# Closings and sorts a few ticks earlier, one more slot with rectified maxima, and the third key product ahead of the stage

**Profiler page.** How to read it: one execution, slowest core, us unless ns; L and a number is a source line. 1 busy time by engine, 2 the same in 40 slices (tenths; PEclk the granted TensorE clock), 3 DMA queues, 4 the chain that set the end, 5 groups by cost and what they waited for, 6 DMA issues and landing times.

```text
span 2023.1 us, 30454 instructions
## 1 busy us (share of the span) xinstructions
PE 1576.9 (78%) x7623; PEld 572.9 (28%) x7746; DVE 1455.7 (72%) x8751; ACT 1029.4 (51%) x1935; POOL 600.4 (30%) x1047
## 2 busy tenths in 40 slices
PE   2768997899998888888988788878787867856332
PEld 1422232233333232322332233223232212222111
DVE  3124745566668786678777877887778968899996
ACT  0001662454655665657676757676766654632211
POOL 5010011110121433224342434243423432344443
PEclk9995997999999998899989998999899987976565
DMA  1020211212204030313031302222020020000000
GB/s 42 21 47 27 43 23 46 49 33 58 48 20 82 21 41 6 55 43 71 1 60 42 70 1 42 50 49 43 27 35 32 12 50 6 27 1 11 1 12 11
DMA packets 42729, 68.73 MB, mean 34 GB/s; under 512 B 11092, under 2 KB 17720, under 8 KB 42552
## 3 DMA queue, kind: packets, MB, share of 16 engines
q1 hardware_dynamic: 42552, 66.77, 15.8%
HBM read 43.28 MB, written 22.94 MB: 33 GB/s over the span
## 4 chain that ended last, share of the span: by engine, by line
PE 49%; DVE 30%; ACT 8%; issue 7%; DMA 3%; SPq 2%; another core or an unknown queue 1%; POOL 0%; ACTq 0%; POOLq 0%; DVEq 0%
PE PS L1191 8%; PE PS L1219 7%; PE PS L1209 7%; PE PS L1272 6%; DVE simr L964 4%; DVE srt L969 4%; DVE candr L984 3%; PE PS L1148 3%; ACT P L800 3%; DVE candr L996 3%; DVE srt L958 3%; DVE rel L1020 2%; DMA part_scratch<-parts 2%; DVE top L978 2%; DVE mx L1023 2%
## 5 line engine op out<-in xcount | busy, mean ns | idle before, releaser
L800 ACT ACTIVATE P<-PS 128x512 f32<-128x512 f32 x1024 | 566.7, 595 | 139.2 <-PE PS L1209 108.8
L1209 PE MATMUL PS<-Qs,Ks 128*128 128x512 bf16 x908 | 358.1, 398 | 89.1 <-ACT P L800 86.3
L1191 PE MATMUL PS<-Ks,Qs 128*128 128x512 bf16 x698 | 281.0, 406 | 84.5 <-DVE mx L1020 41.5
L1023 DVE TENSOR_REDUCE mx<-PS 128x1 f32<-128x512 f32 x384 | 247.0, 684 | 136.1 <-PE PS L1191 112.3
L782 ACT ACTIVATE rel<-PS 128x512 f32<-128x512 f32 x320 | 191.3, 598 | 257.3 <-PE PS L1191 253.1
L1020 DVE CUSTOM_DVE_ANT_0 rel<-rel,PS 128x512 f32<-128x512 f32 x320 | 217.2, 679 | 113.6 <-PE PS L1191 75.5
L1219 PE MATMUL PS<-P,vt 128*32 128x512 f32 x2048 | 285.4, 631 | 0.4
L1209 PEld LDWEIGHTS PS<-Qs,Ks 128*128 128x128 bf16 x1024 | 103.5, 102 | 542.5 <-ACT P L800 414.1
L1148 PE MATMUL PS<-sim_w,TC 128*128 128x512 f32 x256 | 168.9, 748 | 58.7 <-ACT sim L755 53.7
L964 DVE MATCH_REPLACE8 simr<-srt,sim 128x64 f32<-128x64 f32 x1024 | 200.2, 208 | 0.0
L1191 PE MATMUL PS<-Kd,Qs 128*128 128x512 bf16 x319 | 128.2, 402 | 39.3 <-ACT P L800 20.1
(11 more groups left out here) (168 smaller groups left out, 2141.7 us busy)
## 6 DMA issues: line engine op xcount, KB each, us to landing
part_scratch<-parts SPq DMA_DIRECT2D x48, 256.0 KB, 2.2
Qs<-part_scratch SPq DMA_DIRECT2D x96, 128.0 KB
Ks<-part_scratch SPq DMA_DIRECT2D x96, 128.0 KB
xc<-in_x SPq DMA_DIRECT2D x8, 512.0 KB, 4.6
t_scratch<-T SPq DMA_DIRECT2D x8, 512.0 KB, 3.0
T_res<-t_scratch SPq DMA_DIRECT2D x8, 512.0 KB, 5.1
X_res<-in_x SPq DMA_DIRECT2D x8, 512.0 KB, 5.8
out_dram<-late SPq DMA_DIRECT2D x16, 256.0 KB, 2.0
```

Of the source, the lines that this page charges most:

```text
L800: act.activation(P[:, d % 2, n % HEADS, :], PS[:, ST[n % 2], :], ACT.Exp, scale=float(HD) ** -0.5).then_inc(p_ready, 1)
L1023: dve.tensor_reduce(mx[:, q % 2, row, kh:kh + 1], PS[:, MX[kh], :], AX.X, ALU.max).then_inc(mx_done, 1)
L1191: pe.matmul(PS[:, MX[kh], :], Qs[o % 2][:, h, q0:q0 + 128], keys_of, start=True, stop=True).then_inc(mx_ready, 1)
L1209: pe.matmul(PS[:, ST[n % 2], :], Ks[s][:, h, 128 * c:128 * c + 128], half_of(Qs[s][:, h, :], half), start=True, stop=True).then_inc(st_rea ...
```

**Timings so far.**

| | before |
|---|---|
| median of 3 runs | 2024.99 us (2021.5 to 2033.08) |
| profiled execution | 2024.92 us, span 2023.1 us |
| busy over the span | PE 78%, DVE 72%, ACT 51%, POOL 30% |
| 450 to 550 us, busy of 100 us | PE 94.56, DVE 63.75, ACT 54.10 |
| 700 to 1600 us, busy of 900 us | PE 758.55, DVE 708.66, ACT 588.22, POOL 315.47; granted clock 0.95 |
| 1814 to 2023 us, busy of 209 us | PE 87.49, DVE 187.40, ACT 42.71, POOL 89.74; granted clock 0.57 |
| line 1023, a reduction of 128 x 512 (DVE) | 684 ns each, x384 |
| line 782, a rectified tile of 128 x 512 (ACT) | 598 ns each, x320 |
| line 1020, the combined operation (DVE) | 679 ns each, x320 |

**Computes.**

```python
# block: cv1, then twice: conv 3x3, attention, 1x1 conv, added; then cv2 over all pieces
logits = einsum('bhdi,bhdj->bhij', q, k + r) * HD ** (-0.5)   # 1024 x 1024 for each head
out = einsum('bhij,bhdj->bhdi', softmax(logits), v)
x = x + cbs(concatenate(ys), cv2_w, cv2_bn)
# feed-forward part: 16 lists of 64 similarities for each pixel
sx, ix = top_k(sim[0], 16); sy, iy = top_k(sim[1], 16)
all_scores = sx[..., :, None] + sy[..., None, :]
scores, pk_idx = top_k(all_scores, 16)                        # 8 heads
h = softmax(scores) * gelu(x . down[pk_idx]);  t = t + h . up[pk_idx]
```

**Modification.** One more attention has rectified maxima (the sixth, ordinal 5). The closings move from ticks 73, 105, 137, 169, 201, 217, 255 and 271 to 66, 98, 130, 162, 194, 217, 250 and 271, by their first tick. The sorts began at ticks 83, 115, 147, 179, 211, 238, 265 and 281, and the list ended at 301; now they begin at 74, 106, 138, 170, 202, 228, 258 and 279, and it ends at 299. In each tick TensorE makes the third product for the maxima ahead of the stage and not behind it, and ScalarE rectifies it ahead of the stage and of the fourth exponential.

```diff
-        RECTIFIED_FROM = 6
+        RECTIFIED_FROM = 5
...
         for f in range(B):
-            s0 = START[2 * f + 4] if f < B - 3 else START[13] if f == B - 3 else START[15] if f == B - 2 else END
-            CLOSE_AT.append(place("close", f, list(range(s0 + 3, s0 + 8)), CLOSE))
+            s0 = START[2 * f + 3] + 12 if f < B - 3 else {B - 3: START[13] + 3, B - 2: START[15] - 2, B - 1: END + 3}[f]
+            CLOSE_AT.append(place("close", f, list(range(s0, s0 + 5)), CLOSE))
...
-        SORT_AT = [CLOSE_AT[f] + 10 for f in range(B)]
-        SORT_AT[B - 3] = (SORT_AT[B - 4] + SORT_AT[B - 2]) // 2
+        SORT_AT = [CLOSE_AT[f] + 8 for f in range(B)]
+        SORT_AT[B - 3] += 3
         SORT_AT.append(SORT_AT[-1] + 20)
...
# ScalarE, in each tick
                 for d in attend_at(tick):
                     exponential(HEADS * d + 2)
+                for n in scores_at(tick)[2:3]:
+                    if rectified(n // 2):
+                        rectify(n // 2)
                 if tick in STAGE:
                     stage(tick, *STAGE[tick])
...
                 for d in attend_at(tick):
                     exponential(HEADS * d + 3)
-                for n in scores_at(tick)[2:3]:
-                    if rectified(n // 2):
-                        rectify(n // 2)
...
# TensorE, in each tick
                 for n in tiles[1:2]:
                     scores(n)
+                for n in tiles[2:3]:
+                    scores(n)
                 if tick in STAGE:
                     stage(tick, *STAGE[tick])
...
                 for n in rest[2:3]:
                     shifted(n)
-                for n in tiles[2:3]:
-                    scores(n)
                 if tick in HIDDEN_AT:
```

**Predicted.** Under the attention TensorE was taken to set the pace with VectorE and ScalarE, behind the last attention VectorE alone. 30 us minus 11 plus 5 made 24 us less, 2001 us, range 1987 to 2016.

**Outcome.** The kernel now needs 1.2% more time.

The changed kernel took 2049.88 us (median of 3 runs, 2048.43 to 2052.88), the kernel before 2024.99 us. The ratio is 1.0115 with a 95% interval of 1.007 to 1.016: slower by about 1.2%. The profiled execution has a span of 2051.1 us.

What follows compares the result with a forecast made beforehand.

Steps and rivals of the forecast that it cites:

- The tail: Behind the last attention: earlier sorts leave 2.3 fewer units there, at 12.9 us each, 30 us off.
- What the moved units cost under the attentions: Under the attentions: extra sort units fill ticks 74 to 82, 9 times 1.2 us, 11 us given back.
- The sixth rectified slot: Its rectified maxima take about 22 us from VectorE and give ScalarE 19 us, half hidden: 3 us gained.
- Closing image 6 in the gap before the last attention: In the gap before the last attention: closing image 6 there gives some 2 us.
- The reordered products: Inside each tick: the second row's maximum can start before a long stage; counted as nothing.
- The rival named in the forecast: In-order TensorE stands at the third product, 0.2 us in each of 250 ticks, sorts waiting: 2040 us; slower 0.07.

**Why the prediction was wrong.**

The forecast was 2001 us and clearly faster; the kernel took 2049.88 us against 2024.99. The main cause is the third product for the maxima, moved ahead of the stage, in the five slots whose maxima are not rectified. With that move kept out of these slots alone and all else of the change in place, the kernel took 2010.32 us, 1.0% faster than before; with it the kernel is 1.2% slower. A second step failed too: with the whole new order inside the tick put back and the rest of the change in place, the kernel took 2026.32 us, no faster than before and outside the forecast's range.

- **The tail (the stretch behind the last attention): held, its size in part by luck.** The forecast took 2.3 sort units of 12.9 us out of the tail, 30 us. Three units left it (240 instructions of line 958 became 192), still 12.9 us apart, which would be 39 us, and the stretch fell from 234 to 202 us: more units left than forecast, and each gave less.
- **What the moved units cost under the attentions: mis-sized.** The forecast said 11 us, for ticks 74 to 82 only, from ticks of 5.0 us without the sort and 6.7 us with it; it called that difference of 1.7 us an upper bound and took 1.2 without a reason, and for all later ticks it took nothing, as the number of units for each tick stays. With the closings and sorts moved alone, the last attention ended 31 us later, and the kernel was no faster than before (ratio 1.0015, 0.9993 to 1.0037). Slots 3 and 4, with the first moved closing and ticks 74 to 82, took 16 us more, 12 of them in slot 3, where the closing begins now and no sort unit does. Slots 5 to 13 took 22 us more with 38 units begun instead of 37, and the last two slots 6 us less. So the greater part is not the price of the units that were taken in, but comes with the new places of closings and sorts; which of the two it is, no run separates. VectorE was busy for 77% of the stretch from slot 3 to the end of the attentions, which looks like room, yet its idle time there stayed at 303 and 308 us. In the code the engines wait for each other inside each tick, in a fixed order; that this is why work put into a tick lengthens it fits these numbers, but is argued and not shown.
- **The sixth rectified slot: 3 us forecast, not settled.** Alone it took 2024.9 us, ratio 1.0001 (0.9967 to 1.0035), which agrees with nothing and with 3 us gained.
- **Closing image 6 in the gap before the last attention: 2 us, not settled.** With closings and sorts moved alone the slot with the gap took 134.3 instead of 139.9 us and the last slot 79.7 instead of 80.2, but 6 sort units begin in the slot with the gap then and not 7.
- **The reordered products, counted as nothing: the step that failed.** The forecast asked only what starts earlier. It didn't ask who must have emptied the bank of PSUM (the memory for TensorE's products) that the third product writes. The first and third products share one bank. In a slot that isn't rectified the first is emptied by VectorE's reduction (684 ns), which starts only after the product. Before, a shifted tile and, where the tick has one, the stage lay between and covered it. Now TensorE comes to the third product at once and waits, 70 times and 29.9 us from slot 0 to slot 5, against 13 times and 5.3 us with the move kept out of these slots. In a plain tick this costs 0.05 us, since the first and the third product start 1.16 us apart before and after; in 30 of the 80 ticks, most of them with a stage or other work behind the product, it costs 0.4 to 0.8 us, 17 us in all. Writing the third product of slots 0 to 3 to an idle bank, in the same order, gave 2022.55 us: 27 of the 40 us came back, which shows that the shared bank is behind the larger part, be it by the waits or by the clock that came with them. The Trainium skill states the two halves of this: in "PSUM — Partial Sum Buffer", section "Engine vs sequencer instructions", that matmuls start and complete in program order, and in "Perfetto Trace Analysis", section "Matmuls", that independent groups should rotate through different banks so that one's evacuation overlaps the next's matmuls. The trace agrees with both: the products behind the waiting one stood with it (0.35 us idle at 224.81 us), and with a third bank the wait shrank (from 38.6 to 16.7 us between 100 and 600 us).
- **Half of the loss shows as clock.** Slot 1, which ends in a gap of six ticks, took 132 us instead of 112 with the move kept out of the unrectified slots. The same work kept TensorE busy for 115 us at a granted clock of 0.77, against 94 us at 0.92, while its idle time was 17 and 18 us. Its last tick with the gap took 54 us at 0.59 against 38 us at 0.91. With the idle bank, TensorE was busy in slot 1 for 108 us at 0.81. So the longer time at the lower level doesn't hang on the waits for the reduction alone; what it hangs on is open, since no run took it by itself.
- **The rival named in the forecast** was of the right kind, with TensorE standing at the third product, and put at 2040 us with a chance of 0.07 for slower. Its own terms, 0.2 us in each of 250 ticks, are 50 us, which on 2001 us is 2051 and not 2040; that this comes near the measured time is luck. The waits for the reduction are 0.4 us (29.9 by 70) in the ticks of five slots, and in the rectified ones the move didn't cost: with the whole order put back the kernel took 2026.32 us, with the new order in rectified slots only 2010.32 us. There ScalarE empties the first bank, and the wait at the third product is 0.25 us (31.1 by 126). Why the kernel gains is not shown: TensorE's wait for VectorE's combined operation fell from 58.4 to 42.0 us, but that for the rectified tile rose from 0.4 to 31.1. What is seen is a granted clock of 0.97 instead of 0.94 from slot 5 to slot 14, and that the gain comes only with the moved closings and sorts. With them, slots 5 to 13 took 974 us in the old order and 955 in the new; without them 951 and 956.

The sum, in spans of profiled executions: closings and sorts take 32 us off the tail and give 31 back under the attentions; the sixth slot shows no change; the new order then gains 14 us in rectified slots and loses 43 us in the others. That is 2023 less 32 plus 31 less 14 plus 43, 2051 us. The terms are differences of runs taken one after the other, so they add up by themselves, and they hold only in that order: on the kernel before, the new order alone cost 48 us (2076.47 against 2028.06), where 43 less 14 would be 29.

**What to carry to other kernels.**

Before an instruction is moved forward on an in-order engine, look up which buffer it writes, which engine empties that buffer, and what work covered this until now; a move that is good for one way of emptying it can be bad for another, so make it conditional on the way. Idle time on an engine under a tightly ordered schedule isn't room: VectorE's was 303 and 308 us here before and after work was moved under it. And two parts of a change can act on each other, so measure each of them alone as well as taken out of the whole: the new order gained 14 us in the rectified slots on top of the moved closings and nothing in slots 5 to 13 without them.

**What the runs showed of the hardware that wasn't expected.**

The granted clock in slot 1 changed with the order of the products. Windows of 20 us of the kernel before (us, then PE, PEld, DVE, ACT and POOL busy with instructions, clock, DMA share, GB/s), with 0.75 for one window and full clock in the next:

```profile
340.00:360.00 20.00, 16.94 (x74) 5.15 (x74) 10.98 (x20) 1.77 (x3) 2.47 (x3) 0.75 0.15 53
360.00:380.00 20.00, 16.78 (x74) 5.38 (x76) 13.12 (x22) 8.55 (x16) 3.46 (x3) 1.00 0.14 34
```

and after, with 40 us at 0.50, which is the level of 1.2 GHz, while TensorE did 60 and 41 instructions in the two windows and was still 82 and 92% busy:

```profile
360.00:380.00 20.00, 16.45 (x60) 4.49 (x61) 7.97 (x15) 1.19 (x2) 1.87 (x2) 0.50 0.15 53
380.00:400.00 20.00, 18.37 (x41) 3.96 (x38) 7.04 (x11) 2.56 (x5) 0.00 (x0) 0.50 0.00 0
```

Just before, from 340 to 360 us, TensorE had been 85% busy at a clock of 0.93. Over the whole of slot 1 the clock was 0.77, 0.79 and 0.81 in the three profiled kernels with the move in all slots, and 0.89 to 0.92 in the five with the third product behind the stage there. Time and clock go together also between executions of one kernel: with the order put back, the shortest of ten took 2011.31 us at a mean clock of 0.906 and the longest 2039.36 us at 0.891.
